# Block loop of a graph network: the second turned copy moves to ScalarE, one square root moves to the end of ScalarE's turn, the first turns do not wait for the small vectors

## What was changed

The copy of direction 1's turned sums leaves VectorE's turn `i` (block `i`) and goes to ScalarE's turn `i` (block `i - 1`), right behind the copy to `stage`. In ScalarE's turn the square root that waits for `r_stat` goes from ahead of the turned-row copies to the end of the turn. The wait for the small vectors goes from ahead of turn 0 to VectorE's turn 1; the router's turning goes to TensorE's turn 3 and its copy to VectorE's turn 4.

```diff
--- before.py
+++ after.py
@@ -562,6 +562,7 @@
         def _(a):
 
             a.nop().then_inc(st_copied[0], 1)
+            a.nop().then_inc(st_copied[1], 1)
             a.nop().then_inc(xT_copied, 1)
 
             bh = blk_h[0:RP, TO * (RC + 1):TO * (RC + 1) + RC]
@@ -654,14 +655,14 @@
                     a.wait_ge(sT_ready[1], b + 1)
                     a.activation(stage.rearrange("p (d b w) -> p d b w", d=2, b=1), A2[:, :, bass.ds(b, 1), :],
                                  ACT.Copy).then_inc(staged, 1)
+                if has(i, 1):
+                    a.wait_ge(sT_ready[1], i + 1)
+                    a.activation(ST[:, 1], ps[1][:, 0:6 * P].rearrange("p (k n) -> p k n", k=6),
+                                 ACT.Copy).then_inc(st_copied[1], 1)
                 if has(i, 3):
                     b = i - 3
                     a.wait_ge(x1_stat, b + 1)
                     a.activation(sm(2, 1), sm(12, 2)[:, 1:2], ACT.Sqrt, bias=eps_c).then_inc(x1_std, 1)
-                if has(i, 2):
-                    b = i - 2
-                    a.wait_ge(r_stat, b + 1)
-                    a.activation(sm(0, 1), sm(13, 2)[:, 1:2], ACT.Sqrt, bias=eps_c).then_inc(r_std, 1)
                 if has(i, 0):
                     b = i
                     a.wait_ge(sT_ready[0], b + 2)
@@ -677,6 +678,10 @@
                     a.wait_ge(block_done, b + 1)
                     a.wait_ge(xT_ready, b + 1)
                     a.activation(xn_c, arena[:, bass.ds(b * SW + D, D)], ACT.Copy).then_inc(xn_staged, 1)
+                if has(i, 2):
+                    b = i - 2
+                    a.wait_ge(r_stat, b + 1)
+                    a.activation(sm(0, 1), sm(13, 2)[:, 1:2], ACT.Sqrt, bias=eps_c).then_inc(r_std, 1)
 
             for i in range(DEPTH):
                 turn(i)
@@ -724,7 +729,6 @@
 
 
             v.nop().then_inc(summed, RING)
-            v.nop().then_inc(st_copied[1], 1)
             v.nop().then_inc(agg_read, 1)
             v.nop().then_inc(picked, 1)
             done(v.memset(eps_c, EPS))
@@ -969,11 +973,6 @@
             v.nop().then_inc(loop_done, 1)
 
 
-            v.wait_ge(rows_in, 16 * 6)
-            v.wait_ge(rwT_ready, 1)
-            done(v.tensor_copy(rwT, ps[3][:, 512:512 + 2 * NX]))
-            v.nop().then_inc(rwT_copied, 1)
-
             rinv = sm(1, NBLK)
             done(v.tensor_tensor(rinv, S0[:, :, SW - 1], S1[:, :, SW - 1], ALU.add))
             done(v.tensor_scalar(rinv, rinv, 1.0, None, ALU.max))
@@ -1004,9 +1003,6 @@
                     v.wait_ge(agg_ready, b + 1)
                     v.scalar_tensor_tensor(v_a, bf_r, col(arena, b * SW + SW - 1), ps[2][:, 0:D],
                                            ALU.mult, ALU.add).then_inc(agg_read, 1)
-                if has(i, 0):
-                    v.wait_ge(sT_ready[1], i + 2)
-                    v.tensor_copy(ST[:, 1], ps[1][:, 0:6 * P].rearrange("p (k n) -> p k n", k=6)).then_inc(st_copied[1], 1)
                 if has(i, 3):
 
                     b = i - 3
@@ -1057,6 +1053,11 @@
                     v.bn_aggr(sm(13, 2), sm(10, 6)).then_inc(r_stat, 1)
 
             for i in range(DEPTH):
+                if i == 1:
+                    v.wait_ge(rows_in, 16 * 6)
+                if i == 4:
+                    v.wait_ge(rwT_ready, 1)
+                    v.tensor_copy(rwT, ps[3][:, 512:512 + 2 * NX]).then_inc(rwT_copied, 1)
                 turn(i)
             with v.Fori(DEPTH, NBLK) as i:
                 turn(i)
@@ -1233,12 +1234,14 @@
             tiles(W_GROUP, 2 * GROUPS)
 
             pe.wait_ge(loop_done, 1)
-            pe.wait_ge(rows_in, 16 * 6)
-            for kk in range(2):
-                last = nc.tensor.transpose(ps[3][:, 512 + kk * NX:512 + (kk + 1) * NX],
-                                           rw_raw[:, kk * P:(kk + 1) * P], ident[0:NX, 0:NX])
-            last.then_inc(rwT_ready, 1)
-            pe.wait_ge(rwT_copied, 1)
+
+            def router_turned():
+                pe.wait_ge(rows_in, 16 * 6)
+                for kk in range(2):
+                    last = nc.tensor.transpose(ps[3][:, 512 + kk * NX:512 + (kk + 1) * NX],
+                                               rw_raw[:, kk * P:(kk + 1) * P], ident[0:NX, 0:NX])
+                last.then_inc(rwT_ready, 1)
+
             def transposes(d, b):
                 pe.wait_ge(st_copied[d], b + 1)
                 for kk in range(6):
@@ -1284,6 +1287,10 @@
                     last.then_inc(logits_ready, 1)
 
             for i in range(DEPTH):
+                if i == 3:
+                    router_turned()
+                if i == DEPTH - 1:
+                    pe.wait_ge(rwT_copied, 1)
                 turn(i)
             with pe.Fori(DEPTH, NBLK) as i:
                 turn(i)
```

## What the kernel has to compute

```python
def _L0_gnn_ref(H, E, ht, W_fwd, b_fwd, W_back, b_back, gamma, beta):   # H = _layernorm(x)
    # raw = [H[idx], E, H[idx] + E, H[idx] * E];  messages = raw @ W.T + b, forwards and backwards
    agg = segment_sum(messages, msg_dst)          # the sum per node
    agg = agg / jnp.maximum(cnt, 1.0)[:, None]
    x = jax.nn.leaky_relu(agg, 0.01) + H
    return _layernorm(x) * gamma + beta

def _L0_ffn_ref(x, router_w, router_b, W1, b1, W2, b2):                  # x = _layernorm(x1)
    idx = jnp.argmax(x @ router_w.T + router_b, axis=-1)                 # one of 32 experts
    h = relu(x @ W1[idx] + b1[idx])
    return relu(h @ W2[idx] + b2[idx])

x = x + _L0_gnn_ref(...)
x = x + _L0_ffn_ref(...)
```

## Baseline

| | |
|---|---|
| time, median of 3 runs (lowest to highest) | 2255.58 us (2253.83 to 2261.09) |
| the profiled execution: its own time; its span | 2260.0 us; 2258.2 us |
| busy over the whole span: PE, DVE, ACT, POOL | 74%, 67%, 52%, 60% |
| 1860 to 1900 us: PE, DVE, ACT busy of 40 us | 37.34, 30.31, 15.85 us |
| 1900 to 1950 us: PE, DVE, ACT busy of 50 us | 42.58, 37.37, 19.15 us |
| 1950 to 2000 us: PE, DVE, ACT busy of 50 us | 43.65, 37.16, 18.81 us |

### Its profile

How to read it: one execution, slowest core, us unless ns; L and a number is a source line. 1 busy time by engine, 2 the same in 40 slices (tenths; PEclk the granted TensorE clock), 3 DMA queues, 4 the chain that set the end, 5 groups by cost and what they waited for, 6 DMA issues and landing times.

```text
span 2258.2 us, 38782 instructions
## 1 busy us (share of the span) xinstructions
PE 1661.5 (74%) x5334; PEld 978.2 (43%) x5334; DVE 1507.7 (67%) x3247; ACT 1178.5 (52%) x3433; POOL 1351.7 (60%) x1413
## 2 busy tenths in 40 slices
PE   4566666666666766676668999999999989882581
PEld 1233333332332333333334555555555567771571
DVE  6464666665656655565558999999999857775132
ACT  6455566656665656665566555555555433330240
POOL 3276777777777777777775777777777600002104
PEclk6689888889888888889989999999999999995795
DMA  6557555555555555555555767767667721050344
GB/s 186 183 154 254 153 155 150 153 150 156 148 156 154 151 153 154 157 152 152 156 152 156 202 197 205 203 195 205 196 200 206 178 45 33 28 100 33 120 144 136
DMA packets 297903, 347.70 MB, mean 154 GB/s; under 512 B 112179, under 2 KB 251638, under 8 KB 296593
## 3 DMA queue, kind: packets, MB, share of 16 engines
q1 hardware_dynamic: 231224, 158.05, 26.2%
q0 software_dynamic: 64992, 176.66, 26.1%
q10 hardware_dynamic: 1654, 12.64, 1.4%
HBM read 260.17 MB, written 87.11 MB: 154 GB/s over the span
## 4 chain that ended last, share of the span: by engine, by line
PE 30%; issue 23%; POOL 20%; DMA 14%; DVE 9%; DVEq 1%; ACT 1%; POOLq 1%; SPq 1%; ACTq 0%
PE ps L1227 16%; POOL X L491 10%; PE ps L1228 8%; POOL rows_by_src L500 7%; DMA X<-h_rows,X 3%; DMA rows_by_src<-X,slot_to 3%; DMA X<-to_table 2%; DMA outputs_by_expert<-X 2%; PE ps L1252 1%; POOL rows_by_expert L547 1%; POOL X L557 1%; DMA X<-rows_by_src 1%; PE ps L1323 1%; DMA arena<-in_dst_dram 1%; DVE arena L960 1%
## 5 line engine op out<-in xcount | busy, mean ns | idle before, releaser
L1227 PE MATMUL ps<-X,PROH 128*128 128x512 f32 x1760 | 1016.2, 661 | 409.6 <-DVE PROH L931 408.3
L491 POOL DMA_INDIRECT X<-h_rows,X x880 | 844.9, 960 | 351.7 <-issue 217.9
L946 DVE TENSOR_TENSOR arena<-arena,ps 128x769 f32 x880 | 835.9, 950 | 23.0 <-PE ps L1228 21.8
L612 ACT ACTIVATE PROH<-dist,ones_m 128x128 f32<-128x128 f32 x880 | 353.4, 402 | 593.5 <-PE ps L1228 561.0
L931 DVE TENSOR_TENSOR PROH<-X 128x256 f32<-128x256 f32 x880 | 378.5, 430 | 394.4 <-DMA X<-h_rows,X 292.2
L1227 PEld LDWEIGHTS ps<-X,PROH 128*128 128x128 f32 x1760 | 343.9, 208 | 549.5 <-DVE PROH L931 503.9
L1228 PEld LDWEIGHTS ps<-PROH 128*128 128x128 f32 x1760 | 359.8, 204 | 476.7 <-issue 476.7
L1228 PE MATMUL ps<-PROH 128*128 128x257 f32 x1760 | 560.6, 402 | 0.0
L500 POOL DMA_INDIRECT rows_by_src<-X,slot_to x416 | 420.8, 1012 | 141.1 <-issue 120.4
L609 ACT ACTIVATE dist<-iota_f,key_blk 128x128 f32<-128x128 f32 x440 | 176.7, 402 | 14.4
L609 ACT ACTIVATE dist<-iota_f,X 128x128 f32<-128x128 f32 x440 | 170.8, 388 | 1.1 <-DMA X<-rows_by_src 1.1
(11 more groups left out here) (215 smaller groups left out, 977.8 us busy)
## 6 DMA issues: line engine op xcount, KB each, us to landing
X<-rows_by_src SPq DMA_DIRECT2D x440, 129.0 KB
X<-in_edge_attr_dram SPq DMA_DIRECT2D x440, 128.0 KB
X<-h_rows,X POOLq DMA_INDIRECT x880
rows_by_expert<-w_gnn ACTq DMA_DIRECT2D x1, 7168.0 KB
X<-rows_by_expert SPq DMA_DIRECT2D x14, 512.0 KB, 3.9
outputs_by_expert<-X SPq DMA_DIRECT2D x14, 512.0 KB, 3.1
X<-to_table SPq DMA_DIRECT2D x440, 3.0 KB
rows_by_src<-X,slot_to POOLq DMA_INDIRECT x416, 2.7
```

Source lines behind the costliest of these rows:

```text
L491: g.indirect_dma_start(out=Xv[:, u, at_:at_ + D], out_offset=None, in_=table_rows[:, :], in_offset=bass.IndirectOffsetOnAxis(ap=Xi[:, u, 2 ...
L612: a.activation(OHv[:, u % RING, :], dist[:, (u % 2) * P:(u % 2 + 1) * P], ACT.Relu, scale=-1.0, bias=ones_m[:, 0:1]).then_inc(oh_ready, 1)
L946: v.tensor_tensor(sums, sums, ps[u % RING][:, 0:SW], ALU.add).then_inc(summed, 1)
L1227: nc.tensor.matmul(acc[:, 0:512], OHv[:, u % RING, :], Xv[:, u, 0:2 * D], start=True, stop=True)
```

## Timing with the edit

Run time went down by 1.1%.

The kernel after the change takes 2230.86 us (median of four runs, 2230.02 to 2238.14) against 2256.97 us before: a ratio of 0.989, with a 95% interval of 0.9864 to 0.9917, or 26 us less.

What follows compares the result with a forecast made beforehand. VectorE was taken to bound the loop at 8.75 us a turn, with TensorE next; 16 us from the loop plus 6.5 us at the start, off 2255.6, gave 2233 us, range 2225 to 2243.

Steps and rivals of the forecast that it cites:

- The main cause: Block loop, full turns: VectorE sets the pace; moving the copy takes 0.95 us from its 8.75 us turn, leaving 7.80 us.
- The earlier start: Before block 0: its turning can begin at 1817.1 instead of 1824.01, no longer behind the router's matrix; counted 6.5 us.
- The step that failed: the square root: ScalarE's loop turn: moving the square root last removes TensorE's 0.85 us wait per turn, bringing TensorE to about 7.9 us.
- The sum: Whole kernel: 16 us from the loop plus 6.5 us at the start, 22.5 us off 2255.6.
- The loop term: Block loop: both VectorE and TensorE land at 7.8 to 7.9 us; 0.85 us for each of 19 turns, 16 us.
- The filling turns: Loop's filling turns: they run on TensorE and give nothing more.
- The way to a slower kernel: TensorE's clock in the loop: slow product sets in ten turns cost 39 us, about 2272 us; chance of slower 0.03.

## Looking back

### Why the prediction was right, and where its steps were not

- **The main cause: VectorE set the loop's turn, and the copy left it.** The prediction said that VectorE's own list of steps sets the length of a turn, and took the copy's 0.95 us out of a turn of 8.75 us. With the copy alone moved to ScalarE, where it takes 0.79 us, the kernel took 2233.99 us against 2257.69, and a turn fell to 7.41 us; the block stage (from the first copy to `stage` to the end of the last pick) became 19.2 us shorter, of the 24.7 us of the whole change. In the whole change the 18 turns from block 5 to block 23 fell from 155.93 to 139.92 us, 16.0 us, where the prediction had 16 us for 19 turns.
- **The earlier start.** The prediction gave 6.5 us, since the first turning waited until 1824.0 us for vectors that it does not read. With this part alone (the first turns no longer wait for the small vectors) the stretch to block 0's statistics fell by 6.8 us and the kernel took 2250.22 us against 2257.69; in the whole change that stretch fell by 7.3 us, of which 6.8 us lie between the stage copy and the first turning (8.40 to 1.59 us). The two parts do not add up in full: with both, the stage is 4.0 to 5.5 us shorter than with the copy alone; the loop gives the rest back (see GpSimd below).
- **The step that failed: the square root.** The prediction held that TensorE needs 7.9 us a turn, and gets down to it only once the square root no longer keeps back the copies on ScalarE that TensorE waits for; so it priced the move of the square root at 0.85 us a turn, TensorE's average wait. Moved alone, the square root brought no gain that can be measured (2255.31 us, ratio 0.9982 to 1.0002): between 1880 and 1940 us TensorE's 6.9 us of waiting for ScalarE became 5.0 us of waiting for VectorE's pick. And the copy moved alone, with the square root left in its place, gave turns of 7.41 us that TensorE filled from end to end. The wait was the slack of an engine that kept pace with a slower one; it went away by itself when that one got faster. TensorE's own turn was 7.41 us and not 7.9: the 0.85 us was an average that took in three turns without the wait, while in the middle of the loop it was 1.15 us a turn (6.9 us in six turns). Most of the 0.2 us that then remain is overlap that the wait takes away: the six transposes ahead of it end 0.82 us after their start, and where nothing holds TensorE up the next step begins after 0.66 us.
- **The sum, in part by luck.** The loop term was right in size, but put together otherwise. VectorE's turn could fall by 1.34 us, from 8.75 to 7.41, and did with the copy alone, where the prediction saw 0.85 to 0.95. The whole change gave part of that back, and its 18 turns averaged 7.77 us: so the forecast of 7.8 to 7.9 us nearly came out, though with the copy alone both engines did 7.41 us, and though the square root brought nothing that can be measured.
- **A term that was left out: GpSimd beside VectorE.** Of VectorE's 8.75 us about 0.36 us was no work of its own: where GpSimd's addition (of beta, to the rows of a later block) fell on the leaky ReLU that step took 0.74 to 0.89 us and not 0.43, and in the last turns, where the two do not meet, a turn was 8.39 us. With the copy alone the addition fell on the batch statistics, which did not slow down (0.43 us), and the turn was 8.39 less 0.95, or 7.44 (7.41 measured). In the whole change it fell on the residual step, 0.69 and 0.72 us in two traces (1880 to 1940 us) against 0.49, the gap ahead of that step was 0.11 us longer for a reason that stays open, and most turns took 7.5 to 7.9 us. So the loop keeps less with the earlier start than without it, where it had 7.41 us. The Trainium skill, SBUF — State Buffer, section "Who interferes with whom", says that a VectorE instruction with two SBUF inputs contends with a GpSimd instruction that reads SBUF, and that one with a single SBUF input in an ordinary mode does not. The traces agree: the steps that slowed down take two inputs of 128x256 values from SBUF (the leaky ReLU the same tensor twice; 0.43 us alone, up to 0.89 us beside GpSimd), the statistics take one (0.43 us either way).
- **Small terms.** The filling turns, from which the prediction expected nothing, gave 1.4 us (38.62 to 37.27). On the other side the faster loop ran into the load of the experts' weights: one turn of 9.41 us, 1.9 us over the one ahead of it, waiting for GpSimd's addition on a block's rows, whose load stood behind those of the weights in SyncE's list. The prediction had neither; they nearly cancel.
- **The way to a slower kernel did not come.** The prediction saw it in TensorE's clock, since one set of twelve products had taken 4.54 us and not 2.59 before the change. In the first trace of the whole change the granted clock of TensorE was 1.00, its full 2.4 GHz, from 1830 to 2010 us. Between 1875 and 1955 us TensorE was busy for 77.85 of 80 us (69.98 before), so the shorter turn left it less idle, not more. With the copy alone the slower clock did come, once: after TensorE had stood idle for 2.44 us the granted clock was 0.57 from 1986 to 1990 us, one set took 4.10 us and the turn 8.69 us.

The stage was predicted to gain 22.5 us, and gained 24.7 us in one trace and 23.2 us in another. The medians lie 26 us apart; what the stage does not show of that lies in code that the change does not touch, which varies by a few us from execution to execution (the stretch ahead of the loop by 8 us over the eight traces, from 1811.5 to 1819.5 us).

### What to carry to other kernels

In a pipeline of engines with lists in order, ask whose steps follow each other without a wait for another engine; here only what left that list shortened the turns by a clear amount, and the waits of the other engines vanished or moved by themselves. Before a wait is priced as a gain, ask whether it is slack against the slowest engine: here 0.85 us a turn was worth nothing that could be measured. And compare one step's time across turns: a step that takes 0.43 us in some and 0.89 us in others may be held up by a neighbour, so look at what runs beside it; here a change of rhythm removed that in one kernel and moved it to another step in the next.

### What had not been expected of the hardware

A GpSimd addition of 128x256 float32 values that starts 0.1 us ahead of a VectorE step with two SBUF operands went with 0.89 us for that step, which takes 0.43 us alone, while beside batch statistics, with one operand, nothing was lost (0.43 us). ScalarE copied 128x768 float32 values out of PSUM in 0.79 us, where VectorE needed 0.95 us.
